# Moving the low halves of the attention rows from GpSimd to VectorE in a fused attention and expert kernel

**Profile.** How to read it: one execution, slowest core, us unless ns; L and a number is a source line. 1 busy time by engine, 2 the same in 40 slices (tenths; PEclk the granted TensorE clock), 3 DMA queues, 4 the chain that set the end, 5 groups by cost and what they waited for, 6 DMA issues and landing times.

```text
span 1587.7 us, 46516 instructions
## 1 busy us (share of the span) xinstructions
PE 1336.1 (84%) x17920; PEld 1080.8 (68%) x17920; DVE 1107.0 (70%) x3374; ACT 968.9 (61%) x1713; POOL 569.2 (36%) x588
## 2 busy tenths in 40 slices
PE   4698898998998977988888888888876768989884
PEld 3587787887877755665565655566554668988884
DVE  4388973478974356787878777787786656766663
ACT  2466675675775547676767666767653335665654
POOL 2000000000000003465656565656554345666565
PEclk9799998999999979999999999999997889999997
DMA  3878987787779542345333333333324235554441
GB/s 110 133 172 162 192 193 149 156 184 156 168 185 180 126 167 84 104 157 166 118 111 121 111 118 111 118 111 122 108 85 140 61 94 162 174 161 146 130 129 68
DMA packets 178796, 216.16 MB, mean 136 GB/s; under 512 B 59026, under 2 KB 117140, under 8 KB 177684
## 3 DMA queue, kind: packets, MB, share of 16 engines
q1 hardware_dynamic: 164756, 175.15, 44.4%
q0 software_dynamic: 13824, 38.03, 6.6%
HBM read 107.47 MB, written 53.86 MB: 102 GB/s over the span
## 4 chain that ended last, share of the span: by engine, by line
PE 49%; DVE 28%; issue 10%; SPq 4%; DMA 4%; ACT 3%; POOL 1%; another core or an unknown queue 0%; DVEq 0%; POOLq 0%; ACTq 0%
PE bank L349 9%; PE bank L351 9%; PE bank L350 8%; PE bank L1681 3%; DVE phi L1234 2%; PE bank L1697 2%; PE bank L1917 2%; DVE phi L1081 2%; DVE st L1285 2%; PE bank L1827 2%; DVE inversion L1109 2%; PE bank L1682 2%; PE bank L1871 2%; PE bank L1842 2%; PE bank L1708 2%
## 5 line engine op out<-in xcount | busy, mean ns | idle before, releaser
L634 POOL TENSOR_TENSOR xl<-x_raw,xh 128x512 fp32r<-128x512 f32 x60 | 79.4, 1344 | 681.5 <-ACT xh L886 681.5
L862 ACT ACTIVATE phi<-bank,nlt,invt 128x512 f32<-128x512 f32 x256 | 185.5, 786 | 56.6 <-PE bank L1794 54.4
L739 ACT ACTIVATE phi<-bank,invt 128x512 f32<-128x512 f32 x256 | 163.1, 686 | 90.8 <-PE bank L1682 90.7
L655 POOL DMA_INDIRECT rows_dram<-x,place_i x128 | 143.1, 1118 | 136.3 <-DVE place_i L1352 103.4
L673 POOL DMA_INDIRECT out<-phi,tile_to x156 | 152.9, 980 | 52.0 <-issue 37.9
L1681 PE MATMUL bank<-l_hh,k_hl 128*128 128x256 f32 x512 | 147.6, 319 | 26.3 <-DMA k_ha<-key_aug 12.2
L1081 DVE TENSOR_SCALAR phi<-phi,phi_max,phi_min 128x1024 f32<-128x1024 f32 x128 | 103.7, 810 | 90.8 <-ACT phi L739 90.7
L1234 DVE TENSOR_SCALAR phi<-phi,phi_max,phi_min 128x1024 f32<-128x1024 f32 x128 | 104.6, 819 | 64.5 <-ACT phi L862 64.4
L945 ACT ACTIVATE phi<-bank,tile_g 128x256 f32<-128x256 f32 x156 | 69.5, 476 | 129.4 <-PE bank L351 82.0
L1476 DVE SCALAR_TENSOR_TENSOR phi<-bank,tile_g,phi 128x256 f32<-128x256 f32 x156 | 70.6, 478 | 96.6 <-ACT phi L945 65.6
L1682 PE MATMUL bank<-l_lo,k_ha 128*128 128x256 f32 x512 | 133.5, 291 | 0.0
(11 more groups left out here) (274 smaller groups left out, 4124.7 us busy)
## 6 DMA issues: line engine op xcount, KB each, us to landing
x_raw<-in_xT SPq DMA_DIRECT2D x64, 512.0 KB, 4.5
tile_in<-rows_dram SPq DMA_DIRECT2D x156, 130.0 KB
x_tok<-in_x SPq DMA_DIRECT2D x32, 512.0 KB
attn<-den_dram SPq DMA_DIRECT2D x64, 256.0 KB
k_hl<-attn_h SPq DMA_DIRECT2D x32, 256.0 KB, 4.6
k_ha<-attn_h SPq DMA_DIRECT2D x32, 256.0 KB, 5.2
k_hl<-attn_l SPq DMA_DIRECT2D x32, 256.0 KB, 6.0
k_ha<-key_aug SPq DMA_DIRECT2D x128, 64.0 KB, 3.1
```

Of the source, the lines that this page charges most:

```text
L655: nc.gpsimd.indirect_dma_start(out=rows_dram, out_offset=bass.IndirectOffsetOnAxis(ap=place_i[:, p % 2, t:t + 1].bitcast(u32), axis=0), in ...
L739: nc.scalar.activation(phi[:, n], bank[6 + s][:], ACT.Exp, scale=invt[:]).then_inc(exp_done, 1)
L862: nc.scalar.activation(phi[:, i], bank[4 + i % 4][:], ACT.Exp, bias=nlt[:, c // CPB, i:i + 1], scale=invt[:]).then_inc(qexp_done, 1)
```

**Old kernel.**

- Median of 3 runs: 1585.44 us (1584.55 to 1587.3)
- The profiled execution, its own time: 1589.56 us
- Its span: 1587.7 us
- TensorE (PE) busy: 1336.1 us, 84%
- VectorE (DVE) busy: 1107.0 us, 70%
- ScalarE (ACT) busy: 968.9 us, 61%
- GpSimd (POOL) busy: 569.2 us, 36%
- Mean granted TensorE clock: 0.946 of full speed

**Task.**

```python
# x: (8, 2048, 256) float32; 16 heads of 16; 64 landmarks; 8 experts, top 2
Q, K, V = heads(x @ Wq.T + bq), heads(x @ Wk.T + bk), heads(x @ Wv.T + bv)
landmarks = K[:, :, landmark_idx, :]
Phi_Q = exp(-sq_dists(Q, landmarks) / temperature)
Phi_K = exp(-sq_dists(K, landmarks) / temperature)
W = exp(-sq_dists(K, landmarks)[:, :, landmark_idx, :] / temperature) + 1e-6 * eye(64)
out = Phi_Q @ solve(W, Phi_K^T @ V)
norm = maximum(Phi_Q @ solve(W, sum(Phi_K)), 1e-10)
x = layernorm(x + merge(out / norm) @ Wo.T + bo)
gates = softmax(top2(x @ Wg.T + bg))
x = layernorm(x + sum over the 2 chosen experts of gate * (x @ We[e] + be[e]))
```

**Modification.**

`attn_lo`, which subtracts the high half from the attention rows (128x512 elements for each half s), is taken out of GpSimd's turn and put into VectorE's: s = 0 ahead of the two query halves, s = 1 behind them. The subtraction, its wait and its semaphore are the same. The chunk is the same, since GpSimd's `a + 1` before the end of its turn is VectorE's `a` of the next.

```diff
@@ block.gpsimd
-            def attn_lo(c, s):
-                if absent(c):
-                    return
-                pool.wait_ge(attnh_ready, 2 * c + s + 1)
-                nc.gpsimd.tensor_tensor(attn_l[:, s], attn[:, s], raw(attn_h[:, s]), ALU.subtract).then_inc(attnl_ready, 1)
...
                 scatter(p + 1, 0)
-                attn_lo(a + 1, 0)
-                attn_lo(a + 1, 1)
                 scatter(p + 1, 1)
@@ block.vector
+            def attn_lo(c, s):
+                if absent(c):
+                    return
+                dve.wait_ge(attnh_ready, 2 * c + s + 1)
+                V.tensor_tensor(attn_l[:, s], attn[:, s], raw(attn_h[:, s]), ALU.subtract).then_inc(attnl_ready, 1)
...
                 normalise(a, 1)
                 if begins_batch(q + 1):
                     landmark_values((q + 1) // CPB)
+                attn_lo(a, 0)
                 queries_lo(n, 0)
                 queries_lo(n, 1)
+                attn_lo(a, 1)
                 invert_denominators(a + 1)
```

**Outcome.** The kernel now needs 1.2% more time.

| | before | changed kernel |
|---|---|---|
| Median of the runs taken together | 1584.99 us | 1602.91 us |
| Ratio, 95% interval | | 1.0122 [1.0096, 1.0147] |
| Span of the profiled execution | 1587.7 us | 1602.5 us |
| VectorE busy | 1107.0 us | 1146.1 us |
| GpSimd busy | 569.2 us | 476.9 us |

The change makes the kernel 17.9 us slower. VectorE gained 39.1 us of work, GpSimd lost 92.3 us, and neither figure is the loss.

What follows compares the result with a forecast made beforehand. The prediction took a ring of TensorE and VectorE, in turns of about 19 us, to bound the kernel where the change acts. 28 turns at 0.55 us add 15.4 us, giving 1601 us, range 1590 to 1608 us.

Steps and rivals of the forecast that it cites:

- What sets the turn: TensorE's transposes of the normalised rows wait for VectorE's query halves, whose banks they reuse; both conditions meet within 0.1 us.
- The price of the first low half: Put ahead of VectorE's query halves, it delays the transposes and the output projection by about 0.55 us a turn.
- The number of turns: Turns with both query halves, and transposes in the next: 28, so 28 x 0.55 us is 15.4 us.
- The second low half and the inversion of the denominators: Behind VectorE's query halves, the one ends before the copies, the other slides into a 2.22 us wait; cost nothing.
- What GpSimd gives back: GpSimd loses 2.95 us a turn, buying nothing; rival: its low halves gate, about 1567 us, chance 0.05 for faster.

**Why the prediction was right.**

The change takes the subtraction that makes the low halves of the attention rows (what is left of each value beside its rounded high half) from GpSimd and gives it to VectorE. The first of the two subtractions stands ahead of VectorE's two query halves (the same kind of remainder, for the next queries), the second behind them. The kernel became 17.9 us slower (ratio 1.0122 [1.0096, 1.0147]); 1601 us was forecast and 1602.91 measured. The main step of the forecast holds; two of its terms were too small.

**What sets the turn.** The forecast said that TensorE's transposes of the normalised rows wait for VectorE's query halves, whose banks they reuse, with less than 0.1 us of slack. This was right, and it is the main cause: the first subtraction, put ahead of the query halves, delays the transposes and all that hangs on them. In the changed kernel the transposes start 0.68 us after the attention matmuls ahead of them have ended, where it was 0.08 us. When each pair of transposes waits for its own query half alone, with all of VectorE's work left where it is, the ratio to the kernel before falls to 1.0035; with both low halves behind the query halves it falls to 1.0028. In both, VectorE does the same work as in the changed kernel, so its load is not the cause of most of the loss. The traces say more than the forecast did: the slack was nothing. The transposes start 0.15 us after the second query half has ended in 26 of 28 turns of the kernel before, and in all 28 of the changed one.

**The price of the first low half.** It was put at 0.55 us a turn, a little under the 0.59 us from the start of a subtraction of the same shape, which takes 0.68 us, to the next operation. With no slack to take off, the full distance counts: the operation took 0.68 us and the plain turn grew from 18.93 to 19.53 us, by 0.60 us. The Trainium skill, "VectorE: DVE Perf Modes", section "The TRN2 errata — SBUF-src ops pay a fixed extra latency per instruction", gives 691 ns for an fp32 `tensor_tensor` add of 512 elements; the traces agree to within 2% (median 682 ns).

**The number of turns.** 28 times 0.55 us was 15.4 us, and 28 is the number of turns in which the transposes start behind the query halves. Between the first and the 28th write of the places (the sorted position of each token, written once a turn) lie 27 turns. They grew by 16.80 us, 0.62 us each. The forecast took one plain turn for all. But the seven turns that begin a batch mostly grew from some 20.35 to 21.08 us, since the query halves start 0.72 us after the first low half there.

**The second low half and the inversion of the denominators.** They were said to cost nothing behind the query halves. In a plain turn that fits: the second half ended at 918.45 and the output projection opened at 919.87; VectorE's wait for ScalarE ahead of its next clamp shrank from 2.22 to 1.62 us and did not vanish. In the last of the 27 turns it does not. VectorE has no idle time over 0.15 us there, and the turn grew by 1.20 us, two operations of 0.60 us; with only the first low half moved it grew by 0.70 us. This step missed there, by about half a microsecond in the whole kernel.

**What stays open.** With both halves behind the query halves a plain turn keeps 0.14 us, with the copies that follow the transposes starting that much later, and a turn that begins a batch mostly 0.5 us, with TensorE pausing among its denominators for nothing that the trace shows. No run explains either. The ratio of 1.0028 [1.0000, 1.0056] just touches no change; the 1.0035 [1.0013, 1.0057] of the split wait does not.

**What GpSimd gives back.** The forecast said nothing, although the waits view charged 17.9 us of TensorE's idle time to GpSimd's low halves. With the subtraction left out of the kernel before, so that GpSimd only signalled, the ratio was 0.9994 [0.9966, 1.0022], and the same 17.9 us stood in the view as "issue". What the output projection waits for is ScalarE's copy of the transposes, which ends 0.07 us before it opens; GpSimd had ended about 1 us earlier. The projection's first matmul starts 0.10 us after that copy has ended in every such turn of the stage, in the traces of both kernels and of all four variants.

**What to carry to other kernels.**

Before an operation is put into an engine's list, ask who waits for what stands behind it: a subtraction on an engine that is 70% busy cost 0.60 us in a plain turn, the whole distance from its start to the next operation, since it stood ahead of an operation on which TensorE's next work hung with no slack. The same subtraction behind that operation cost next to nothing in a plain turn, and its full 0.60 us in the one turn where the engine had no idle time. If it has to move there, put it behind that operation, or split the wait by buffer so that only the half that is touched gates. And where a waits view names a releaser, compare the end of that releaser with the end of the wait; one that ended 1 us early is not the cause.

**What the runs showed of the hardware.**

VectorE and GpSimd hold each other up. With only the first low half moved to VectorE, its subtraction of two operands in SBUF took 1.22 us when GpSimd's subtraction ran from 1145.21 to 1146.47 us and VectorE's began at 1145.80, against 0.68 us otherwise. GpSimd's took 1.26 us there. In the kernel before it was the other way round: the first of GpSimd's two subtractions, which starts 0.10 us after a VectorE multiplication of two operands in SBUF, took 1.72 us and the second 1.27 us. The Trainium skill, "SBUF — State Buffer", section "Who interferes with whom", says that a VectorE instruction with two SBUF inputs contends with a GpSimd instruction that reads SBUF, and that the later one is blocked until the first ends. By that rule VectorE's pass could begin only at 1146.47; it ended at 1147.02, 0.55 us later. That is 0.13 us less than it takes alone, so the trace agrees with the rule but for these 0.13 us.

The surplus of that run, whose median is 26.5 us above the kernel before where the changed kernel's is 17.9 us above, also shows how a short delay can grow. In each of the seven turns that begin a batch TensorE was idle for about 1.5 us ahead of the transposes, and in four of the seven such turns the granted clock then fell (in one of them to 0.63 over 3 us, between its levels of 1.2 and 2.4 GHz). Those four took 23.1 to 24.3 us, the other three 21.6 to 21.7 us, so that the same gap cost some 1.5 us more where the clock fell; why it did in four and not in all stays open. In the same turn of the changed kernel, with 0.23 us of idle time ahead of the transposes, the clock stayed at 1.00.
